# Experts' raw weights loaded and split as three pieces with own waits, the final combination in the experts' block, quartered loads of residual and shared results, early constants, and the router's work of one iteration inside the next

### What is the reference?

```python
def _L1_ffn_ref(x, Wg_s, Wu_s, Wd_s, Wg_r, Wu_r, Wd_r, W_router, expert_bias):
    K_ACTIVE = 2
    ...
    g_s = jax.nn.silu(jnp.einsum('td,edf->etf', xf, Wg_s))
    u_s = jnp.einsum('td,edf->etf', xf, Wu_s)
    shared_out = jnp.einsum('etf,efd->td', g_s * u_s, Wd_s)
    logits = xf @ W_router + expert_bias
    top_vals, top_idx = jax.lax.top_k(logits, K_ACTIVE)
    rw = jax.nn.softmax(top_vals, axis=-1)
    combine = jnp.zeros((T, E), xf.dtype).at[jnp.arange(T)[:, None], top_idx].set(rw)
    g_r = jax.nn.silu(jnp.einsum('td,edf->etf', xf, Wg_r))
    u_r = jnp.einsum('td,edf->etf', xf, Wu_r)
    out_e = jnp.einsum('etf,efd->etd', g_r * u_r, Wd_r)
    routed_out = jnp.einsum('etd,te->td', out_e, combine)
    return (shared_out + routed_out).reshape(B, S, D)
...
    x = _L0_conv_ref(x, ...)
    t = _to_tokens(x)
    t = t + _L1_attn_ref(_ln_t(t), L1_attn_qkv_w, ...)
    t = t + _L1_ffn_ref(_ln_t(t), L1_ffn_Wg_s, ...)
```

### What does the change do?

- The raw weights of an expert arrive in three DMAs (two halves of gate and up, then down), each with a semaphore of its own. ScalarE waits for each piece before it makes that piece's high part, VectorE makes each low part as soon as its high part is there, and SyncE reloads each piece as soon as both are done.
- The shared expert's raw weights and the constants of the experts' stage are loaded in the second stage; the splits of the shared expert and of the first tokens stand ahead of the ranking, and the first gate and up products ahead of the ranking's matmuls. Clearing of the padding is in two parts.
- The residual and the shared results come in four quarters each, issued by GpSimd in the first four routed steps, not whole on SyncE's queue.
- The final gathers and sums stand in the experts' block; the gathered rows lie in the space of the gate and up weights.
- In the second stage, transposes, parts and logits of iteration `it - 1` are done inside iteration `it`, with operand tiles and banks of their own; both halves of the next MLP's second product then follow each other.

```diff
--- before.py
+++ after.py
...
@@ -1499,12 +1502,15 @@
                         load_tokens(it + 1)
+                    if it:
+                        store_logits(it - 1)
                     u_ok.wait(sp, it, 2)
                     sp.dma_start(X3d[it * PAIR:(it + 1) * PAIR, :].rearrange("(t p) c -> p t c", p=P), U[:, :, :])\
                         .then_inc(u_out.sem, 16)
                     zu_ok.wait(sp, it, NT)
                     sp.dma_start(HNd[it * PAIR:(it + 1) * PAIR, :].rearrange("(t p) c -> p t c", p=P), ZU[:, :, :])\
                         .then_inc(z_out.sem, 16)
+                def store_logits(it):
                     lg_ok.wait(sp, it, 1)
@@ -1515,8 +1521,10 @@
                 load(rawv[:, :, :], T["b_wv"])
+                load_early(sp)
                 for it in range(NIT):
                     step(it)
+                store_logits(NIT - 1)
                 u_out.wait(sp, NIT, 0)
...
@@ -1617,9 +1627,13 @@
                     more = it + 1 < NIT
-                    for u in range(2):
-                        apply(it, 1, u)
-                        high_parts(it, 1, u)
+                    apply(it, 1, 0)
+                    high_parts(it, 1, 0)
+                    if it:
+                        for u in range(2):
+                            high_parts(it - 1, 3, u)
+                    apply(it, 1, 1)
+                    high_parts(it, 1, 1)
                     if more:
@@ -1630,8 +1644,9 @@
                         apply(it, 3, u)
-                    for u in range(2):
-                        high_parts(it, 3, u)
+                    if not more:
+                        for u in range(2):
+                            high_parts(it, 3, u)
 
...
@@ -1662,6 +1677,12 @@
                     dve.scalar_tensor_tensor(shift0[:, :], mv0[:, :, 0], -1.0, rs0[:, :], ALU.mult, ALU.mult).then_inc(m0_ok.sem, 1)
+
+                def router(it):
+                    lg_ps.wait(dve, it, 1)
+                    lg_out.wait(dve, it, 0)
+                    dve.tensor_tensor(lg[:, :, :], LOGITS.rearrange("p (t e) -> p t e", e=E), bc(RBIAS, 1, NT), ALU.add)\
+                        .then_inc(lg_ok.sem, 1)
 
@@ -1675,6 +1696,9 @@
                         low_parts(it, 1, u)
+                        if u == 0 and it:
+                            for k in range(2):
+                                low_parts(it - 1, 3, k)
 
@@ -1685,6 +1709,8 @@
                         ins.then_inc(q_ok.sem, 1)
+                    if it:
+                        router(it - 1)
                     for j in range(NT):
@@ -1724,12 +1750,10 @@
                         normalize(U, u, mu_ok)
-                    for u in range(2):
-                        low_parts(it, 3, u)
-                    lg_ps.wait(dve, it, 1)
-                    lg_out.wait(dve, it, 0)
-                    dve.tensor_tensor(lg[:, :, :], LOGITS.rearrange("p (t e) -> p t e", e=E), bc(RBIAS, 1, NT), ALU.add)\
-                        .then_inc(lg_ok.sem, 1)
+                    if last:
+                        for u in range(2):
+                            low_parts(it, 3, u)
+                        router(it)
 
...
@@ -1840,6 +1866,8 @@
                             k_rd.wait(pe, it, n - 3)
+                            if n == 3:
+                                lg_ok.wait(pe, it, 0)
                             width = 384 if c < 2 else C
@@ -1871,12 +1899,29 @@
+                def logits(it):
+                    lg_ok.wait(pe, it, 0)
+                    for u in range(2):
+                        split(it, 3, u)
+                        for j in range(2):
+                            ins = by_tokens(LOGITS[:, (2 * u + j) * E:(2 * u + j + 1) * E], WR, u, j, slice(0, E), x=xin0)
+                    ins.then_inc(lg_ps.sem, 1)
+
                 def step(it):
                     more = it + 1 < NIT
-                    for u in range(2):
-                        transposes(it, 1, u)
-                        split(it, 1, u)
-                        queries(it, u)
+                    transposes(it, 1, 0)
+                    if it:
+                        for u in range(2):
+                            transposes(it - 1, 3, u)
+                    split(it, 1, 0)
+                    queries(it, 0)
+                    transposes(it, 1, 1)
+                    if it:
+                        split(it - 1, 3, 0)
+                    split(it, 1, 1)
+                    queries(it, 1)
+                    if it:
+                        logits(it - 1)
                     keys(it, 0)
@@ -1920,18 +1965,12 @@
                             hidden(it + 1, 1, p)
-                        second(it + 1, 0)
-                    for u in range(2):
-                        transposes(it, 3, u)
-
-                    lg_ok.wait(pe, it, 0)
-                    for u in range(2):
-                        split(it, 3, u)
-                        for j in range(2):
-                            ins = by_tokens(LOGITS[:, (2 * u + j) * E:(2 * u + j + 1) * E], WR, u, j, slice(0, E))
-                    ins.then_inc(lg_ps.sem, 1)
-                    if more:
-                        second(it + 1, 1)
+                        for u in range(2):
+                            second(it + 1, u)
+                    else:
+                        for u in range(2):
+                            transposes(it, 3, u)
+                        logits(it)
 
...
@@ -2029,14 +2066,13 @@
             emap = sb("emap", [P, NRT], I32)
-            choice = sb("choice", [P, NTT, NCH], I32)
             ids = sb("ids", [P, NRT], I32)
             place = lgt[:, :, 0:NCH].bitcast(I32)
             tile_i, tile_f, scaled = (eq[:, :, n * NCH:(n + 1) * NCH] for n in range(3))
             WG = sb("WG", [P, 4, (E + 1) * 2 * FF], F32R)
+            YK = [WG[:, k, 0:NTT * C].bitcast(F32).rearrange("p (t c) -> p t c", c=C) for k in range(NCH)]
+            gathered = [sem(f"results_in{q}") for q in range(NQ)]
             WD = sb("WD", [P, 2, FT, (E + 1) * C], F32R)
-            rawg = sb("rawg", [P, 2, 2 * FF])
-            rawd = sb("rawd", [P, FT, C])
             XT = sb("XT", [P, 2, C])
...
@@ -2068,15 +2104,6 @@
                     sp.dma_start(lgt[:, :, :], LGd.rearrange("(t p) e -> p t e", p=P)).then_inc(lg_in, 16)
-                    sp.dma_start(HN[:, :, :], XSd[0:NTT * P, :].rearrange("(t p) c -> p t c", p=P)).then_inc(hn_in, 16)
-                    sp.dma_start(ident[:, :], T["ident"]).then_inc(loaded, 16)
-                    sp.dma_start(tri[:, :, :], T["c_tri"]).then_inc(loaded, 16)
-                    sp.dma_start(iota[:, :], T["c_iota"]).then_inc(loaded, 16)
-                    sp.dma_start(choice[:, :, :].bitcast(F32), T["c_choice"]).then_inc(loaded, 16)
-
-                    sp.dma_start(rawg[:, :, :], T["c_gu"][E]).then_inc(w_in, 16)
-                    sp.dma_start(rawd[:, :, :], T["c_d"][E]).then_inc(w_in, 16)
-
                     def load_tiles(it):
@@ -2085,10 +2112,14 @@
+                        gate_up_n = T["c_gu"][bass.ds(n, 1)].rearrange("a p k f -> p (a k) f")
+                        for k in range(2):
+                            sp.wait_ge(w_hi, 3 * n + k + 1)
+                            sp.wait_ge(w_lo, 3 * n + k + 1)
+                            sp.dma_start(rawg[:, k, :], gate_up_n[:, k, :]).then_inc(w_in[k], 16)
                         sp.wait_ge(w_hi, 3 * n + 3)
                         sp.wait_ge(w_lo, 3 * n + 3)
-                        sp.dma_start(rawg[:, :, :], T["c_gu"][bass.ds(n, 1)].rearrange("a p k f -> p (a k) f")).then_inc(w_in, 16)
-                        sp.dma_start(rawd[:, :, :], T["c_d"][bass.ds(n, 1)].rearrange("a p k f -> p (a k) f")).then_inc(w_in, 16)
+                        sp.dma_start(rawd[:, :, :], T["c_d"][bass.ds(n, 1)].rearrange("a p k f -> p (a k) f")).then_inc(w_in[2], 16)
 
@@ -2097,6 +2128,7 @@
                     load_tiles(0)
+                    sp.dma_start(HN[:, :, :], XSd[0:NTT * P, :].rearrange("(t p) c -> p t c", p=P)).then_inc(hn_in, 16)
                     load_weights(0)
@@ -2110,19 +2142,25 @@
                     store_tiles(SHARED - 1)
-
-                    sp.dma_start(X3[:, :, :], X3d.rearrange("(t p) c -> p t c", p=P)).then_inc(x3_in, 16)
-                    for s in range(2):
-                        y_out[s].wait_abs(sp, 16 * SHARED)
-                    sp.dma_start(SH[:, :, :], YSd.rearrange("(t p) c -> p t c", p=P)).then_inc(sh_in, 16)
                     with sp.Fori(SHARED, STEPS - 2) as it:
                         load_tiles(it + 2)
                     for s in range(2):
                         y_out[s].wait_abs(sp, 16 * STEPS)
+                    for q in range(NQ):
+                        for k in range(NCH):
+                            first_row = k * NTT * P + q * TQ * P
+                            sp.dma_start(YK[k][:, q * TQ:(q + 1) * TQ, :],
```

(161 more changed lines are left out.)

16 lines of the change are left out of this document (9 added, 7 removed).

### What did one profiled run look like?

One profiled execution on the slowest core, in us unless ns is written; L12 is line 12 of the kernel. 1 busy time (PEld: TensorE's weight loads), 2 busy tenths in 40 slices (PEclk: granted clock), 3 DMA queues, 4 the chain that ended last, 5 costly groups with the idle time before them and its releaser, 6 DMA issues. The chain is left out here.

```text
span 1055.8 us, 16427 instructions
## 1 busy us (share of the span) xinstructions
PE 792.2 (75%) x5202; PEld 729.3 (69%) x5203; DVE 554.6 (53%) x1441; ACT 395.9 (37%) x1005; POOL 358.7 (34%) x463
## 2 busy tenths in 40 slices
PE   4658778988787287698698789797177766999970
PEld 2547677977786247697697789696177666999960
DVE  6447569687764343625735553544364432444434
ACT  4214648686767015113114113201233432444430
POOL 7104447484657243112102102100267731233320
PEclk9656878999987558877687686785587968999995
DMA  5682551665401300001000100100455325111115
GB/s 180 217 175 93 131 137 42 163 162 140 96 2 31 111 35 16 1 1 31 16 2 16 31 2 1 31 1 30 127 180 193 120 69 153 57 55 53 56 37 179
DMA packets 58524, 83.67 MB, mean 79 GB/s; under 512 B 11720, under 2 KB 48052, under 8 KB 58464
## 3 DMA queue, kind: packets, MB, share of 16 engines
q1 hardware_dynamic: 52240, 70.95, 24.4%
q0 software_dynamic: 5504, 11.07, 3.2%
q10 hardware_dynamic: 720, 0.89, 0.3%
HBM read 48.01 MB, written 34.71 MB: 78 GB/s over the span
## 5 line engine op out<-in xcount | busy, mean ns | idle before, releaser
L1539 POOL TENSOR_TENSOR b_GLO<-b_G,b_GHI 128x256 fp32r<-128x256 f32 x48 | 34.9, 731 | 183.7 <-ACT b_GHI L1611 183.7
L475 POOL TENSOR_TENSOR a_PL<-a_PF,a_PH 98x240 fp32r<-98x240 f32 x96 | 60.1, 646 | 89.5 <-ACT a_PH L609 59.5
L179 PE MATMUL PS<-c_WG,c_XH 128*128 (+1 forms) x224 | 84.8, 379 | 4.3 <-DVE c_XS L2231 3.0
L2367 PE MATMUL PS<-c_WD,c_HH 128*128 (+1 forms) x336 | 70.4, 288 | 20.8 <-DVE c_HL L2236 20.8
L2149 POOL DMA_INDIRECT sc_routed_out<-c_Y,c_ids x40 | 38.5, 962 | 121.5 <-ACT c_Y L2194 121.2
L2243 DVE TENSOR_TENSOR c_H<-PS,c_SG 128x384 f32<-128x384 f32 x56 | 31.0, 554 | 87.4 <-PE PS L179 86.8
L2367 PEld LDWEIGHTS PS<-c_WD,c_HH 128*128 128x128 f32 x336 | 59.9, 207 | 23.3 <-DVE c_HL L2236 22.5
L179 PE MATMUL PS<-c_WG,c_XS 128*128 (+1 forms) x224 | 61.3, 357 | 0.0
L734 DVE TENSOR_TENSOR a_PL<-a_PF,a_PH 98x784 fp32r<-98x784 f32 x48 | 53.8, 1121 | 10.4 <-ACT a_PH L609 10.2
L1611 ACT ACTIVATE b_G<-PS,b_b 128x256 f32<-128x256 f32 x48 | 23.9, 497 | 89.0 <-PE PS L179 89.0
L2194 ACT ACTIVATE c_Y<-PS 128x192 f32<-128x192 f32 x56 | 18.5, 330 | 97.3 <-PE PS L2367 97.3
(11 more groups left out here) (355 smaller groups left out, 2631.9 us busy)
## 6 DMA issues: line engine op xcount, KB each, us to landing
c_rawg<-in_c_gu SPq DMA_DIRECT2D x9, 768.0 KB
a_QA<-sc_rel SPq DMA_DIRECT2D x16, 336.0 KB
c_XT<-sc_sorted SPq DMA_DIRECT2D x56, 96.0 KB, 2.2
a_QA<-sc_qk SPq DMA_DIRECT2D x16, 288.0 KB
a_KA<-sc_qk SPq DMA_DIRECT2D x16, 288.0 KB
sc_sorted<-z_zeros POOLq DMA_DIRECT2D x4, 960.0 KB, 9.7
sc_qk<-a_QKH SPq DMA_DIRECT2D x4, 768.0 KB, 4.0
sc_qk<-a_QKH SPq DMA_DIRECT2D x8, 384.0 KB, 5.6
```

The lines of the kernel that those rows point to most:

```text
L179: ins = nc.tensor.matmul(out, a, b, start=(n == 0), stop=(n == len(terms) - 1 and not more))
L475: ins = pool.tensor_tensor(PL[0:rows, s % 2, cols], PF[0:rows, s % 2, cols], PH[0:rows, s % 2, cols].bitcast(F32), ALU.subtract)
L1539: pool.tensor_tensor(GLO[:, m, tokens(u)], G[:, k % 4, :], GHI[:, m, tokens(u)].bitcast(F32), ALU.subtract)\
L2367: ins = mm(PS[:, tile_banks(s)[0], 0:C], a[:, s, f * P:(f + 1) * P], WD[:, part, f, bass.ds(e * C, C)], start=(n == 0), stop=(n == len(ter ...
```

### How long did it take before?

| what | us |
|---|---|
| median of 3 runs | 1047.74 |
| lowest and highest | 1045.87, 1052.26 |
| the profiled execution, its own time | 1057.56 |
| its span in the profile | 1055.8 |
| PE busy in the span | 792.2 (75%) |
| DVE busy | 554.6 (53%) |
| ACT busy | 395.9 (37%) |
| POOL busy | 358.7 (34%) |
| second stage's last logits stored, from | 742.08 |
| last matmul of the experts, from | 1023.28 |

### What happened to the run time?

Faster: a run takes 4.3% less time than it did.

| | before | after |
|---|---|---|
| median, us | 1047.1 (4 runs) | 1002.08 (4 runs) |
| lowest and highest | 1045.87, 1052.26 | 1000.87, 1006.0 |
| span of the profiled execution | 1055.8 | 1000.2 |
| mean granted clock of TensorE in it | 0.782 | 0.809 |

The ratio is 0.9568, with a 95% interval of 0.9526 to 0.9609: 45 us less. The profiled executions lie 55.6 us apart; the one of the kernel before took 1057.56 us, more than any of its timed runs, and counts as a slow one. 5.0 us of the 55.6 lie ahead of the first normalized tokens of the second stage's Y, which come at 421.98 us before and at 417.02 after; the change adds only the early loads there. In the seven traces with these loads that moment lies anywhere between 412.8 and 424.9 us.

A forecast was written before the change was run, and what follows sets the result against it. Stages run one after another, held by waits between engines and queues. Gains of 10 + 7.5 + 10 + 6 + 8 = 41.5 us, less 3.5, make 38, so 1010 us, 8 times in 10 between 996 and 1027.

The forecast's parts named there:

- Shared phase: Experts' shared phase: with VectorE's own waits, low parts start after the first piece, about 1.4 us sooner per step; 10 us.
- Routed phase: Experts' routed phase: quarters on GpSimd's queue free TensorE's 7.0 us of token waits behind two whole-tensor loads; 6 us.
- Second stage: Second stage: VectorE takes the next Y 7.1 us sooner; 3 to 4 us back at each of three seams; 10 us.
- Start of the experts: Before the places: early constants and weights give 3.8 us, splits out of the ranking's middle 3.6 us; 7.5 us.
- End: Last scatter to the final gathers: what is left after landing is put down to the change of block; 8 us.
- GpSimd: Shared phase: GpSimd's scatters end near 852 instead of 860, just ahead of the first routed result, so should not bound it.
- The risk named for the slower side: Routed steps: GpSimd's eight loads between scatters delay ScalarE's output copies, 2 us a step over twenty steps; about 1080 us.
- Clock: Whole kernel: 3.5 us taken off the gain for a lower clock in denser stretches and for GpSimd's added issues.

### Why was the prediction right, and where its terms were off?

The forecast was 1010 us, 996 to 1027; the measured time is 1002.08 us, 45 us less than before. The main cause of the gain, its largest part by the traces, is the experts' shared phase, where VectorE no longer waits for ScalarE to finish all three pieces of an expert's weights. With the three pieces undone alone, the seven steps between the splits of the routed experts took 80.0 us, not 65.9, and the kernel 1015.99. Measured in the same way, each part against a kernel with that part alone put back, the routed phase without its stall gives 10.5 us, the reordered second stage 5.4 and the end in one block 5.3; the early constants and weights with the new order of the ranking give 7.5, the larger share of it read from the trace before alone. These and the 14.1 us of the pieces add up to 42.8 us. The profiled pair lies 55.6 us apart, of which 5.0 lie ahead of the changed stages, 4.7 in the shared phase and 2.8 in the end without a part that explains them.

That the total came out near is partly luck. The shared and the routed phase were sized 4.1 and 4.5 us too small, the second stage 4.6 us too large, and the 3.5 us taken off for the clock and GpSimd did not show as a loss of the whole.

- **Shared phase, forecast 10 us: right mechanism, too small a size.** The forecast counted only VectorE's wait for ScalarE's third piece, 10.6 us over seven steps. With VectorE's own waits kept, but whole loads, the steps took 70.2 us: 9.8 us less than without pieces, as forecast. In pieces, the loads gave 4.3 us more in the trace (2.7 against three other kernels with the same shared phase, which took 67.5 us), which the forecast did not have: a piece's reload is issued as soon as its low part is made. The kernel with whole loads took 1006.26 us, too near for the timing to prove this part. The last 4.7 us (84.7 to 80.0) are not due to the pieces, and their cause stays open; the granted clock over the seven steps was 0.82 before, 0.90 without the pieces and 0.94 after.
- **Routed phase, forecast 6 us: right mechanism, too small a size.** The wait of 7.0 us for tokens was only the first part of the stall. With the whole loads put back alone it came back as 7.15 us, and the next 12 us ran at a granted clock of 0.64, against 1.00 in the changed kernel; 10.5 us in all, and 1015.39 us for the kernel. In the changed kernel TensorE did not wait for tokens there. The Trainium skill, "DMA: Bandwidth & Descriptors", section "Two DMAs through the same engine are not ordered", has descriptors of one queue of a DMA engine start in order, and section "Queues, rings and completion order" has a DMA engine take turns between the queues that have work for it. By these rules a token load of 96 KB waits behind two loads of 1536 KB in its own queue, and takes turns with GpSimd's quarters, and the two traces agree: 7.15 us of waiting, and none. SyncE was late as well: with the whole loads it issued the first token load at 843.27, not 835.66, and took 4.28 us for it, not 0.34. Size, queue and order of issue were put back together, so their shares stay open.
- **Second stage, forecast 10 us: too large.** The forecast took the next Y 7.1 us sooner and counted 3 to 4 us back at each of three seams between iterations. The next Y is indeed taken that much sooner (0.1 us after the normalization, not 7.25). But the stretch that follows is bound by TensorE, and it now holds the router's products. It grew from 51.2 to 55.3 us in one iteration and to 60.2 in another. From one first normalized Y to the next, and from the last to the last logits, the gains were 6.8, -1.5, 2.1 and -1.7 us: 5.7 in all, not 10. With the old order put back alone the stage took 319.6 us against 314.2, and the kernel 1008.12. Six traces with the new order have 313.8 to 316.9 us, so the gain may be as small as 2.7 us.
- **Start of the experts, forecast 7.5 us: right sum, wrong parts.** It took 3.8 us for the early loads and 3.6 for the splits taken out of the middle of the ranking. With the old order put back, and only the loads early, the places came 21.5 us after the last logits, not 28.1, against 20.6: 6.6 us for the loads and 0.9 for the order. The ranking must wait for the logits to come back from memory, 5.3 us after they were made. The splits in front of it move its start to 8.4 us and shorten it from 16.2 to 12.2 us, so they use up most of what they save behind.
- **End, forecast 8 us, all put down to the change of block: right size, part of the cause.** From the last scatter to the end it was 31.1 and is 23.0 us. With the sum in a block of its own again the gap before the gathers was 9.3 us, against 2.4, and the kernel took 1014.16 us. By the trace the block costs 5.3 us, since the changed kernel's second gathered quarter comes late and VectorE waits 1.46 us for it; in five other kernels with the end in the block it took 21.5 to 22.1 us. The other 2.8 us (31.1 to 28.3) stay open.
- **GpSimd, forecast not to bound: nearly at fault.** Its last scatter of the places began at 841.34, later than the first routed result (839.23), so ScalarE waited 5.5 us for it in three places, the last at 854.49. TensorE was still busy for 10.98 of the 12 us from 848 to 860, against 19.6 of 20 in the stretches behind, so it cost less than 1 us. The risk named for the slower side, 2 us in every routed step, did not show.
- **Clock, forecast to take 3.5 us together with GpSimd's issues.** It was lower in the second stage's denser stretches (0.66 and 0.74, against 0.76), and this goes with that stage's smaller gain. In the shared and routed phases it was higher (0.94 against 0.82, and 0.98 against 0.94). Over the whole execution it did not fall: 0.797 to 0.810 in four runs, and 0.785 to 0.808 in fourteen runs of the kernel before.

The timed costs of the parts, each undone alone, add up to more than the 45 us; the interval of each ratio is some 4 to 8 us wide on each side, and the stretches of the traces are the better measure of each part.

### What carries over to other kernels?

Read a stall together with the clock after it: here a wait of 7 us of TensorE cost 10.5. Compare a stretch over several traces before you believe its last few us: the same second stage took 313.8 to 316.9 us. When work is moved off a chain between engines, look where it lands; if that stretch is bound by TensorE, take its full length off the gain. Where a small load that a step needs stands behind a large one that is wanted later, cutting the large one up and giving it to another queue removed the stall here; which of the two did it was not separated.

### What was not expected of the hardware?

- In the second stage, TensorE was busy for 58.0 of 60.2 us in one stretch of the changed kernel and yet had a granted clock of 0.66 there; in the old order the same stretch had 49.0 busy of 51.2 us and a clock of 0.76. All six traces of kernels with the new order have such a stretch (59.5 to 60.2 us, 0.66 to 0.68), and none with the old order has. Why the clock is lower in a stretch that is as busy stays open.
- The steps of the shared phase come in two lengths, 8.96 and 10.54 us, in the same kernel, with granted clocks of 1.00 (797 to 817 us) and 0.83 (777 to 797 us). Two of the seven steps are long in the changed kernel, and three in others with the same shared phase, which makes 65.9 or 67.5 us.
- A change of block put 6.9 us between the last scatter and the first gather (9.3 against 2.4), but between the second stage and the experts the first load was issued 2.2 us after the store of the last logits (742.08 to 744.32), most of which is that store's own landing (1.7 us).
